# Step tables made among the last weight blocks, both result tables added by TensorE, and two step buffers in PSUM

## The edit

Four things. (1) The step tables' few instructions on VectorE, TensorE and ScalarE stand among the late weight blocks, with their biases in another buffer that is loaded earlier; batch 0 no longer turns two weight blocks, and all fills begin two blocks later. (2) In the end GpSimd adds nothing: TensorE adds each table with a matmul by the identity; 20 matmuls with no use for their result run ahead of it. (3) `a_t` and `sig_t` are single PSUM banks instead of pairs of SBUF buffers, and VectorE waits for the sigmoid one instruction earlier. (4) The parts of b2 are made by VectorE after the steps, and its buffer is another.

```diff
-    WARM_START, WARM_STAGE = 26, 12
+    WARM_START, WARM_STAGE, WARM_END = 26, 12, 20
     def fills_of(b):
-        first = 2 + 6 * (b - 1) if b else 0
-        a, m, t = (2, 2, 2) if b else (0, 0, 2)
+        first = 6 * max(b - 1, 0)
+        a, m, t = (2, 2, 2) if b else (0, 0, 0)
...
+        bias_raw, bias_rows = (xnT[0:E, i * O:(i + 1) * O] for i in range(1, 3))
...
-        b2_f, b2_parts = raw2[:, 0, 0, :], raw2[:, 0, 1, 0:D // 2].bitcast(BF16)
+        b2_f, b2_parts = wks[:, 0, :], wks[:, 1, 0:D // 2].bitcast(BF16)
...
+        a_t, sig_t = bank[6], bank[7]
...
             sp.wait_ge(pad_ready, 1)
+            sp.wait_ge(routed, B)
+            sp.dma_start(bias_raw, b1).then_inc(b1_loaded, 16)
             for e in range(late, E):
                 load_expert(e)
...
-            sp.wait_ge(w_low, 3 * E)
-            sp.dma_start(bias_raw, b1).then_inc(b1_loaded, 16)
+            sp.wait_ge(prod_done, 2 * B - 1)
             for n in range(P // E):
                 sp.dma_start(b2_f[n * E:(n + 1) * E, :], b2).then_inc(b2_loaded, 16)
...
+            sp.wait_ge(w_low, 3 * E)
             for c in range(RING):
                 load_tile(0, c)
...
-            for u, unit in enumerate(UNITS):
-                pool.wait_ge(got_loaded[u], 32)
-                for n in range(0, len(unit), 2):
-                    two = unit[n:n + 2]
-                    pool.tensor_tensor(of_tiles(0, two), of_tiles(0, two), of_tiles(1, two),
-                                       ALU.add).then_inc(pair_added, 1)
...
             for j in range(TB):
                 high_rows(B - 1, j)
                 high_weights(LATE + j)
+                if j == 6:
+                    step_biases_out()
             for n in range(LATE + TB, FILLS):
                 high_weights(n)
...
-            for n in range(LATE + 2, FILLS):
-                turn_weights(n)
+            turn_weights(LATE + 2)
             pe.wait_ge(tiles_ready, 1)
             pe.matmul(tiles_ahead, below[0:E, 0:E], tiles[:, :], start=True, stop=True).then_inc(ahead_done, 1)
+            turn_weights(LATE + 3)
...
+            turn_weights(LATE + 4)
             pe.wait_ge(passed_ready, 2)
             pe.wait_ge(unit_biases_ready, 2)
...
             last.then_inc(step_biases_done, 1)
+            for n in range(LATE + 5, FILLS):
+                turn_weights(n)
...
-            for n in range(8):
+            for n in range(7):
                 biases_of(n)
-            for n in range(N // P):
-                pe.wait_ge(pair_added, n // 2 + 1)
-                pe.matmul(sum_of(n), ident[:, :], of_tiles(0, [n]), start=False, stop=True).then_inc(ffn_summed, 1)
-                if 8 <= n + 2 < N // P:
-                    biases_of(n + 2)
+            keep_busy(WARM_END, bank[7])
+            biases_of(7)
+            for u, unit in enumerate(UNITS):
+                pe.wait_ge(got_loaded[u], 32)
+                for n in unit:
+                    pe.matmul(sum_of(n), ident[:, :], of_tiles(0, [n]), start=False, stop=False)
+                    pe.matmul(sum_of(n), ident[:, :], of_tiles(1, [n]), start=False, stop=True).then_inc(ffn_summed, 1)
+                    if 8 <= n + 2 < N // P:
+                        biases_of(n + 2)
...
             for j in range(1, TB):
                 low_rows(B - 1, j)
                 low_weights(LATE + j)
+                if j == 2:
+                    passed_experts()
+                if j == 3:
+                    step_addresses()
+                    unit_biases()
             for n in range(LATE + TB, FILLS):
                 low_weights(n)
-            passed_experts()
-            step_addresses()
-            unit_biases()
...
                 dve.wait_ge(b_ready, s + 1)
+                dve.wait_ge(sig_ready, s + 1)
                 dve.scalar_tensor_tensor(out=b_t[:, r, :], in0=b_t[:, r, :], scalar=(1.0 - LIMIT) * H_SCALE,
-                                         in1=a_t[:, r, :], op0=ALU.max, op1=ALU.mult).then_inc(m_ready, 1)
-                dve.wait_ge(sig_ready, s + 1)
+                                         in1=a_t[:, :], op0=ALU.max, op1=ALU.mult).then_inc(m_ready, 1)
                 dve.wait_ge(m_ready, s + 1)
                 dve.scalar_tensor_tensor(out=b_t[:, r, :], in0=b_t[:, r, :], scalar=A_SCALE / H_SCALE ** 2,
-                                         in1=sig_t[:, r, :], op0=ALU.mult, op1=ALU.mult).then_inc(act_ready, 1)
+                                         in1=sig_t[:, :], op0=ALU.mult, op1=ALU.mult).then_inc(act_ready, 1)
```

More of the change, by code:

```diff
@@ L203, in moe_block @@
         marks = sb("marks", [P, RING, 2, 2])
-        uT2, a_t, b_t, sig_t, act_hl, y_t = views(
-            [DATA * 2 * D, 2 * 2 * D, 2 * 2 * D, 2 * 2 * D, 2 * 2 * D, RESULTS * 2 * D])
+        uT2, b_t, act_hl, y_t = views([DATA * 2 * D, 2 * 2 * D, 2 * 2 * D, RESULTS * 2 * D])
         uT2, act_hl = (v.bitcast(F16).rearrange("p (r k t) -> p r k t", r=n, k=2 * C)
                        for v, n in ((uT2, DATA), (act_hl, 2)))
-        a_t, b_t, sig_t = (v.rearrange("p (r n) -> p r n", r=2) for v in (a_t, b_t, sig_t))
+        b_t = b_t.rearrange("p (r n) -> p r n", r=2)
         y_t = y_t.rearrange("p (r h n) -> p r h n", r=RESULTS, h=2)
@@ L226, in moe_block @@
         wo_raw = raw2[:, 1]
-        bias_raw, bias_rows = (raw1[0:E, 1].rearrange("p c n -> p (c n)")[:, i * O:(i + 1) * O] for i in range(2))
         bank = [ctx.enter_context(nc.psum_tensor(f"bank{i}", [P, 512], F32)) for i in range(8)]
@@ L328, in moe_block @@
         ffn_vars_ready = sem("ffn_vars_ready")
-        pair_added = sem("pair_added")
         b1_loaded = sem("b1_loaded")
@@ L552, in _ @@
                     scatter(b, j)
-            pool.wait_ge(step_biases_done, 1)
+            pool.wait_ge(w_low, 3 * E)
             pool.memset(gate_quarters[:, :, 3, 1, :], 0.0).then_inc(gate_parts_zeroed, 1)
@@ L762, in _, with step_biases_out @@
                 mix(b + 1, rows_of)
+            def step_biases_out():
+                act.wait_ge(step_biases_done, 1)
+                copy(step_biases[:].rearrange("p s k -> p k s"),
+                     bank[4][:, 0:2 * C * SPAN].rearrange("p (k s) -> p k s", k=2 * C)).then_inc(step_biases_ready, 1)
             attended(B - 1)
@@ L767, in _ @@
                 high_weights(LATE + j)
+                if j == 6:
+                    step_biases_out()
             for n in range(LATE + TB, FILLS):
                 high_weights(n)
-            act.wait_ge(step_biases_done, 1)
-            copy(step_biases[:].rearrange("p s k -> p k s"),
-                 bank[4][:, 0:2 * C * SPAN].rearrange("p (k s) -> p k s", k=2 * C)).then_inc(step_biases_ready, 1)
             def sigmoid(s, c):
                 act.wait_ge(a_ready, s + 1)
-                act.activation(sig_t[:, c % 2, :], a_t[:, c % 2, :], ACT.Sigmoid,
+                act.activation(sig_t[:, :], a_t[:, :], ACT.Sigmoid,
                                scale=ALPHA / H_SCALE).then_inc(sig_ready, 1)
@@ L876, in turn @@
                 elif b:
-                    pe.wait_ge(w_low, fills_of(b)[0].start - 1 + t)
+                    wait(pe, w_low, fills_of(b)[0].start - 1 + t)
                 elif t == 0:
@@ L896, in turn_weights @@
                 for b in range(B):
-                    if n in fills_of(b)[0] or b == 0 and n < 2:
+                    if n in fills_of(b)[0]:
                         pe.wait_ge(xnT_copied, TB // 2 * b + 3 + n % 2)
@@ L1411, in _ @@
                 low_weights(LATE + j)
+                if j == 2:
[3 more added lines that the diff above has]
+                    unit_biases()
             for n in range(LATE + TB, FILLS):
                 low_weights(n)
-            passed_experts()
-            step_addresses()
-            unit_biases()
[L1419 to L1428, removed]
             def clip(m, s, c, k):
                 r, slot = c % 2, c % RING
-                to, ready, most = ((a_t, a_ready, LIMIT), (b_t, b_ready, LIMIT + 1.0))[k]
+                to, ready, most = ((a_t, a_ready, LIMIT), (b_t[:, r, :], b_ready, LIMIT + 1.0))[k]
                 h = bank[2 * r + k]
@@ L1438, in clip @@
                 for i in range(C):
-                    last = dve.tensor_scalar(to[:, r, i * T:(i + 1) * T], h[:, i * T:(i + 1) * T],
+                    last = dve.tensor_scalar(to[:, i * T:(i + 1) * T], h[:, i * T:(i + 1) * T],
                                              bias_ring[:, slot, C * k + i:C * k + i + 1], most * H_SCALE, ALU.add,
@@ L1490, in _ @@
                 dve.tensor_copy(quarters[:, :, 3, 0, :], rest).then_inc(gate_parts_ready, 1)
+            dve.wait_ge(b2_loaded, 16 * (P // E))
+            link(dve.tensor_scalar(b2_f, b2_f, Y_SCALE, None, ALU.mult))
+            link(dve.tensor_copy(b2_parts, b2_f))
+            for n, q in enumerate((P // 4, P // 2, P // 2)):
+                rest, part_rows = b2_f[q:q + P // 4, :], b2_parts[q:q + P // 4, :]
+                link(dve.tensor_tensor(rest, rest, part_rows, ALU.subtract))
```

(4 more changed lines are left out.)

## The program it belongs to

```python
xf = x.reshape(M, H)                                   # M = 4096, H = 256
t = xf * rsqrt(mean(xf * xf, axis=-1, keepdims=True) + EPS) * norm_w
logits = t @ gate_w.T + gate_b                         # E = 16
vals, idx = top_k(logits, 4)
G = zeros((M, E)).at[arange(M)[:, None], idx].set(softmax(vals))
h = einsum('mh,eoh->emo', t, w1) + b1[:, None, :]
a = minimum(h[..., ::2], 7.0)
b = clip(h[..., 1::2], -7.0, 7.0)
act = a * sigmoid(1.702 * a) * (b + 1.0)
y = einsum('emi,edi->emd', act, w2) + b2[:, None, :]
out = x + einsum('me,emd->md', G, y)
# before and around it:
x = x + layernorm(attention(layernorm(x)))
x = x + layernorm(ffn(layernorm(x)))
```

## Where the time went without the edit

| | before |
|---|---|
| median of 3 runs | 610.23 us (609.45 to 610.62) |
| profiled execution: its time / its span | 609.47 us / 607.7 us |
| 182 to 217.5 us (late weight blocks): share of DMA, granted clock | 0.98, 0.50 |
| 237 to 536 us (steps): TensorE / VectorE busy, granted clock | 298.60 / 277.07 us, 1.00 |
| the same: idle time of VectorE ahead of its step instructions | 21.9 us |
| 558 to 570 us (tables loaded): TensorE busy, granted clock | 6.59 us, 0.50 |
| 570 to 608 us (end): TensorE / VectorE / GpSimd busy, granted clock | 17.34 / 28.28 / 16.50 us, 0.81 |

### Profiler output for the unedited kernel

The page is one execution under the profiler, slowest core; times in us unless marked ns, Lnnn a source line. Parts: engine busy times, 40 slices in busy tenths (PEclk is TensorE's granted clock), DMA queues, the critical chain, the costliest instruction groups (busy, mean ns, idle before and its releaser), DMA issues.

```text
span 607.7 us, 14945 instructions
## 1 busy us (share of the span) xinstructions
PE 515.4 (85%) x3909; PEld 439.3 (72%) x3910; DVE 466.7 (77%) x1177; ACT 315.1 (52%) x716; POOL 411.2 (68%) x320
## 2 busy tenths in 40 slices
PE   8998988989245467999999999999999999982852
PEld 5787877868134336888888888888888888861531
DVE  6257796874853347999999999999999999982786
ACT  1464565747243322556665566666665666562344
POOL 1001777777777740878888878888888888885860
PEclk9999999899555559999999999999999999995687
DMA  7941564634599945989999998998998889902953
GB/s 267 367 173 63 175 226 170 239 133 151 182 342 348 352 141 85 118 131 118 141 127 123 135 129 128 114 134 126 127 128 129 130 126 115 136 2 64 404 225 138
DMA packets 162548, 101.20 MB, mean 167 GB/s; under 512 B 118832, under 2 KB 148928, under 8 KB 162000
## 3 DMA queue, kind: packets, MB, share of 16 engines
q1 hardware_dynamic: 133616, 65.06, 44.4%
q0 software_dynamic: 28896, 35.70, 30.9%
HBM read 26.57 MB, written 57.18 MB: 138 GB/s over the span
## 4 chain that ended last, share of the span: by engine, by line
PE 69%; DVE 11%; DMA 6%; SPq 5%; ACT 4%; issue 3%; POOL 1%; DVEq 0%; ACTq 0%; POOLq 0%
PE bank L1058 33%; PE bank L1071 17%; PE bank L856 6%; PE bank L868 4%; PE bank L979 3%; DMA raw<-in_L_ffn_w 2%; PE bank L906 2%; PE bank L1120 1%; DVE W L1313 1%; SPq L397 1%; PE bank L987 1%; SPq L398 1%; DVE X L1200 1%; DMA W<-result_sums 1%; POOL result_sums L567 1%
## 5 line engine op out<-in xcount | busy, mean ns | idle before, releaser
L567 POOL DMA_INDIRECT result_sums<-area,marks x158 | 260.7, 1650 | 71.8 <-ACT area L788 34.0
L1058 PE MATMUL bank<-area,W 128*128 128x256 f16 x1896 | 220.0, 273 | 3.3 <-DMA area<-expert_rows 3.1
L1058 PEld LDWEIGHTS bank<-area,W 128*128 x1896 | 184.7, 98 | 26.5 <-issue 4.8
L546 POOL DMA_INDIRECT expert_rows<-area,row_i x128 | 125.1, 978 | 93.0 <-DVE area L1298 55.8
L1439 DVE TENSOR_SCALAR area<-bank,bias_ring 128x256 f32<-128x256 f32 x316 | 137.9, 478 | 16.3 <-PE bank L1058 6.3
L1071 PE MATMUL bank<-W,area 128*128 x948 | 116.4, 273 | 1.3 <-ACT area L788 1.3
L1071 PEld LDWEIGHTS bank<-W,area 128*128 128x128 f16 x948 | 92.5, 98 | 12.7 <-issue 1.9
L788 ACT ACTIVATE area<-bank,marks 128x256 f32<-128x256 f32 x158 | 74.7, 473 | 44.7 <-PE bank L1071 42.8
L594 ACT ACTIVATE area<-area 128x512 f16<-128x512 f32 x79 | 49.8, 630 | 66.5 <-DVE area L1459 65.7
L906 PE MATMUL bank<-ident,raw 128*128 128x128 f32 x192 | 39.5, 366 | 26.8 <-DMA raw<-in_L_ffn_w 16.9
L1459 DVE SCALAR_TENSOR_TENSOR area<-area 128x512 f32<-128x512 f32 x79 | 54.7, 692 | 8.2
(11 more groups left out here) (174 smaller groups left out, 521.3 us busy)
## 6 DMA issues: line engine op xcount, KB each, us to landing
raw<-in_L_ffn_w SPq DMA_DIRECT2D x32, 256.0 KB
W<-result_sums SPq DMA_DIRECT2D x12, 512.0 KB, 9.5
expert_rows<-zero_rows SPq DMA_DIRECT2D x17, 288.0 KB, 4.4
X<-in_L_attn_x SPq DMA_DIRECT2D x8, 512.0 KB, 8.1
raw<-in_L_ffn_w SPq DMA_DIRECT2D x32, 128.0 KB
result_sums<-zero_rows SPq DMA_DIRECT2D x1, 4096.0 KB, 15.5
result_sums<-X SPq DMA_DIRECT2D x4, 1024.0 KB, 4.0
out<-W SPq DMA_DIRECT2D x6, 512.0 KB, 2.6
```

What stands on the lines that cost most here:

```text
L546: pool.indirect_dma_start(rows, bass.IndirectOffsetOnAxis(ap=row_i[:, side, j * TOP + k:j * TOP + k + 1], axis=0), stage[:, side, j, :], N ...
L567: pool.indirect_dma_start(sums[c % 2], bass.IndirectOffsetOnAxis(ap=marks[:, c, h, 0:1].bitcast(U32), axis=0), y_t[:, c % RESULTS, h, :], ...
L1058: last = pe.matmul(to, of, uT2[:, c % DATA, 2 * u_part + h, :], start=(n == 1), stop=(n == 3 * C))
```

## Expected

TensorE, busy 298.60 of 299 us, was taken to bound the expert steps, so gains come only before and after them: 610.2 - 3.6 - 4.5 + 0.5 = 602.6 us, range 598.5 to 607.5.

## Measured

Run time went down by 1.2%.

Timed beside each other, the kernel before took 609.86 us (median of 4 runs) and the changed one 601.52 us (600.00 to 602.59): a ratio of 0.9884, 95% interval 0.9836 to 0.9931, so 8.3 us or 1.2% faster. The change moved the time as forecast, and the time lies in the forecast range. The two gains of the forecast were both off in size, in opposite directions, and one stretch that differs between the two first profiles turned out not to be the change's.

A forecast was written before the change was run, and what follows sets the result against it.

The forecast's parts named there:

- The two gains of the forecast: Time saved before the expert steps, 3.6 us, and in the end after them, 4.5 us.
- The front, forecast as 3.6 us: Before the steps: first transposing load about 2.4 us earlier, plus about 1.2 us from batch 0's lost weight turns.
- 2.4 us for the wait for the tables: Before the steps: table reads finish earlier, the rows' scatter ends last, so the first load comes about 2.4 us forward.
- The part from batch 0: Before the steps: two weight turns fewer, 1.41 us on VectorE; about 1.2 us should reach the end of GpSimd's scatter.
- The end, forecast as 4.5 us: After the steps: without GpSimd's adds, faster end_bias, an earlier first sum and shorter units; estimated gain 4.5 us.
- an earlier first sum (1.3 us): In the end: with no adds by GpSimd, the first sum comes about 1.3 us sooner.
- shorter units: In the end: a unit of four tiles takes about 4 us, against 3.9 to 5.9 before.
- the five of the forecast: In the end: five units or so beside GpSimd's adds, where end_bias should fall from 1.21 to 0.15 us.
- The steps, forecast as neutral: Expert steps: reading PSUM banks costs nothing (686 against 692 ns); writing the clip into PSUM, without a row, taken as neutral.
- The feared 0.1 us per instruction: Steps: four VectorE bank instructions each 0.1 us longer would lose 8.7 us, giving 611.3 us; chance about one in eight.
- 0.5 us for delays: Steps: an allowance of 0.5 us for delays, taken off the forecast gain.

## Review

### Why the prediction held, though two of its terms were off

The main cause of the gain is the front, the stretch ahead of the expert steps. With the step tables among the late weight blocks (and the fills and b2's parts moved with them) alone, the kernel took 603.89 us against 607.81, a ratio of 0.9936 (0.9900 to 0.9972). The second cause is the end: with GpSimd's additions given to TensorE, and 20 matmuls ahead of them, alone, the ratio was 0.9958 (0.9916 to 1.000), so that time by itself does not prove a gain; it is read from the traces, as told below. The two PSUM banks alone gave 0.998 (0.9949 to 1.001), nothing that the runs resolve.

- **The front, forecast as 3.6 us: right in its mechanism, a little too small.** The forecast said that SyncE's first transposing load would no longer wait for the tables but for the scatter of the rows, and the trace shows just that: the load went from 225.94 to 221.99 us, 0.05 us after the landing of the rows released TensorE. In all traces, the three kernels with the old tables issued it at 225.94 to 227.69 us, the five with moved tables at 221.23 to 222.72. The forecast took 2.4 us for the wait for the tables; its own rows give 225.94 - 223.85 = 2.1. Both are too small because 223.85, the start of TensorE's warming, only bounds the landing: there TensorE had waited for the step biases and not for the rows. In the changed kernel rows land 221.94 - 219.33 = 2.6 us after the last issue, so in the kernel before they had landed at about 222.7 (an estimate: 220.12 + 2.6). The part from batch 0 was counted as 1.2 us: the first scatter did come 57.23 - 55.97 = 1.26 us earlier, but the last was issued only 0.79 us earlier (220.12 to 219.33). By the two traces the 3.95 us are thus 0.8 us of earlier scatter and 3.2 us of no longer waiting for the tables. That split was read from traces and not tried by itself. The forecast did not see that TensorE's warming would now be in the way: it holds TensorE until 227.01, so its first step began only 2.42 us earlier (229.43 before). It cost little, since the next two steps waited 1.2 us for their rows where they had waited 2.2; TensorE's last second layer began 3.61 us earlier (543.15 to 539.54).

- **The end, forecast as 4.5 us: the mechanism was there, the term about twice too large.** The forecast added an earlier first sum (1.3 us) to shorter units; no sum in it leads from these to 4.5. Two kernels that differ in the end alone are 2.1 us apart by their medians, 2.5 us by their spans. In them the tiny VectorE instruction `end_bias` did fall, from 1.22 to 0.15 us, and three units of four tiles fell from 5.94, 5.94 and 4.42 us to 4.43, 4.32 and 4.31. What failed is the rest. The first sum is not sooner: counted from the issue of the table loads, the first statistics came 7.0 to 7.1 us after it with GpSimd adding (three traces) and 7.0 to 9.6 us with TensorE (four), which first has its 20 matmuls to end. With 8 matmuls they came after 6.0 us, but the third unit then waited 2.07 us for its tables, and the kernel, at 600.61 us, was not measurably faster than the changed one beside it (602.21 us). GpSimd slowed fewer units than the five of the forecast: `end_bias` took 1.2 us in four, and 0.76 us in a fifth of the kernel before. The last of the three units above had no addition by GpSimd at all; in it VectorE waited longer for TensorE, whose granted clock was 0.61, and of the 4.66 us that the three had lost against the later pace of 3.88 us, about 1.1 us were the clock, which the forecast did not name. With TensorE adding, the granted clock was 1.00 there; what part of that the 20 matmuls have is not shown. And once GpSimd is done and the clock is full, the old end was the faster one, 3.88 us per unit against 4.31, because TensorE's second pass over each tile lies in the loop that carries the end (ScalarE frees a bank, TensorE adds into it, VectorE takes the statistics, ScalarE scales).

- **VectorE beside GpSimd.** Most of GpSimd's additions of 512 elements took 1.26 us, and `end_bias`, with four elements, took 1.06 us more beside one (1.21 against 0.15). The Trainium skill, in "SBUF — State Buffer", section "Who interferes with whom", says that a VectorE instruction with two inputs in SBUF contends with a GpSimd instruction that reads SBUF. The traces agree: the 1.21 us goes where GpSimd's additions go. Not every such instruction was longer: VectorE's residual addition of 1024 elements took 1.21 to 1.22 us with and without them.

- **The steps, forecast as neutral: right, as far as the runs resolve.** The clip into PSUM takes 488 ns where the one into SBUF takes 475, the two passes that read a bank 686 ns where they took 692, and TensorE stayed busy, 299.00 of 299 us where it had been 298.60. The steps' stretch, from the first transposing load to TensorE's last second layer, moved from 317.21 to 317.55 us; over all traces it lies between 317.21 and 319.34 with SBUF buffers and between 317.55 and 319.88 with banks. The feared 0.1 us per instruction, which would have taken the gain back with 8.7 us, did not appear. The Trainium skill, in "VectorE: DVE Perf Modes", section "The TRN2 errata — SBUF-src ops pay a fixed extra latency per instruction", has a fixed term of 58 cycles for VectorE from SBUF to SBUF and 120 from PSUM to SBUF; these passes read one operand from each, and were 6 ns shorter and not longer, so for them the measurement decides.

- **A difference that is not the change's.** The two first profiles differ by 3.24 us in the drain, the time from TensorE's last second layer to the loads of the tables (14.20 against 10.96 us), and it was tempting to credit the banks: GpSimd's indirect DMAs had a mean of 1650 ns before and 1613 after. With the banks undone in the changed kernel the mean was 1625 ns and the drain 10.76 us; with the banks alone 1624 ns and 10.81. The changed kernel, profiled again, showed 12.00 us. The 14.20 us belonged to that execution and not to the old buffers. What sets it from run to run stays open; in the two executions with the longest drains SyncE's loads of the marks (which go with each step's rows) had waited 8.8 and 10.2 us in sum for result DMAs, in the others 1.2 us at most, but no run tried that as a cause.

- **The sum, and the luck in it.** 3.6 and 4.5 us, less 0.5 us for delays, were forecast: 7.6 us. The parts measured 3.9 and 2.1 to 2.6 us, some 6.0 to 6.5 together. The whole measured 8.3 us beside the first four runs of the kernel before and 5.2 us beside eleven later ones, each ratio within the other's interval. That the forecast was met so closely is in part luck: the end's term was about 2 us too large, which the front's 0.3 us do not make up for, and the four first runs of the kernel before (609.86 us) lie 2 us above the median of the 28 later ones (607.81 us).

### What to carry to other kernels

Small work that stands between two stages belongs where an engine waits for transfers anyway; its worth is the distance from its end to whatever ends next, here the landing of the scattered rows, so find that landing by its own wait and not by the start of something that waits for more. When an operation moves from a helper engine onto the one in the loop, price both: what the helper stops disturbing, and what the loop pays in every unit, those included in which the helper was already done; and look at the granted clock before a slow unit is put down to the helper. And before a difference between two profiles is credited to a change, look at the same stretch in a kernel that lacks that part.

### What the runs showed of the hardware

ScalarE's sigmoid of 128x512 went from 624 ns (SBUF to SBUF) to 582 ns (PSUM to PSUM), while VectorE's clip became 13 ns longer when it wrote PSUM instead of SBUF. The Trainium skill, in "PSUM — Partial Sum Buffer", section "Specifications (TRN2)", says that ScalarE writes faster to PSUM than to SBUF; the 42 ns do not speak against that, but here the source moved too, and no run separates the two. GpSimd also took longer beside VectorE: in the kernel before its additions of the same 128x512 elements took from 1.25 to 2.31 us. TensorE's granted clock was worth 0.53 us per unit of the end: with GpSimd's additions kept, VectorE waited 1.05 us for a unit's first new sum at 0.50 and 0.52 us at 1.00.
